# Attention and mixture-of-experts layer on eight cores: the opening staged and scheduled anew

## The chip, the cores and the metric

One Trainium2 chip; the kernel runs on all 8 cores, each with 2 of the 16 sequences, with no traffic between cores. The time is device microseconds of the slowest core, the median of the runs shown. Engines: PE is TensorE (matmuls; PEld its weight loads), DVE VectorE, ACT ScalarE, POOL GpSimd, SP SyncE, which only issues DMAs here. Each engine runs its instructions in order and waits on semaphores.

## What is computed

For each sequence of 256 tokens and width 256 (16 heads of 16): layernorm; causal self-attention with projections Wq1, Wk1, Wv1, Wo1; a second attention whose queries come from the first one's output and whose keys and values come from a context; a residual; layernorm; 8 experts, of which each token takes the top 2; a residual.

```python
h = _mha(x, x, x, Wq1, bq1, Wk1, bk1, Wv1, bv1, Wo1, bo1, causal=True)
out = _mha(h, encoder_k, encoder_v, Wq2, bq2, Wk2, bk2, Wv2, bv2, Wo2, bo2, causal=False)
...
x = x + _L0_xattn_ref(_layernorm(x, axis=-1), ctx_1024, ctx_1024, ...)
x = x + _L0_ffn_ref(_layernorm(x, axis=-1), W_gate, b_gate, W1, b1, W2, b2)
```

## The kernel before

**Numbers.** fp32 operands are kept as two fp32r parts, a high part (ACT copies) and a low part (DVE or POOL subtracts). A product is high x high, high x low, low x high. Each weight is loaded raw and split so: `weight_high` on ACT, `weight_low` on DVE or, for those in `POOL_SPLITS`, on POOL.

**Stacks.** A score matmul contracts 64 rows per head: 16 elements times 4 blocks (`BLOCKS`). The projections of queries and keys are evacuated from PSUM into staging tiles (`staging_q`; `staging_k`, which lies in the place of two later weights) as copies of high and low parts, and small SBUF-to-SBUF DMAs interleave the blocks into `stack_q` and `stack_k`. In `stack_k` the fourth block is a row of -1, which pairs with the row maxima written later into `stack_q`, so that the second score pass ("shifted", T) comes out as score minus maximum. Before, POOL sets all of it by memsets straight into `stack_k` (`set_minus`: zeros, then -1; twice per sequence), and the three other blocks are moved by 6 DMAs per sequence and layer (`fill_keys`, L331); queries go in 4 DMAs of 256 KB for the first layer (`BOTH_HALVES`) and 8 of half size for the second (`fill_queries`). All of these are issued by SP.

**Order.** The whole kernel is one list of ticks, written by hand. A tick has at most one score head S (two matmuls, then row maxima on DVE) and one shifted head T (two matmuls, exp on ACT, causal mask on POOL); `JOBS_AT` places the other products, named by job: `xt` transposed x, `q1 k1 v1 q2 k2 v2` projections (number 2q + half for q and k), `fold`/`foldb` the product of Wo1 with Wq2 and its bias, `mt` transposed row maxima, `hd`/`ot` the heads, `wo`, `ht`, gate and expert jobs. S heads are at ticks 0 to 7, 9 to 16, 17 to 24, ...; T starts at tick 13. A unit is a layer and sequence of 16 heads: units 0 and 1 are the first layer. `LATE` jobs are evacuated a tick later on ACT and DVE; `SPLITS_AT`, `LOADS_AT`, `CTX_SPLIT`, `LN1_STATS`, `LN1_NORM` place weight splits, weight loads, the context's split and the second sequence's layernorm. Three PSUM banks rotate over the jobs, so PE waits for the evacuation of the third job back.

**Opening.** SP issues x 0, bias, all constants, weight pair Wq1/Wk1, x 1, pair 2, three rows, fold weights, context, pair 3. PE runs 12 matmuls on zeros (`WARM_UP`), then waits for the constants. POOL's `root` (power -0.5) reads its exponent from the constants. ACT's first `exponent` waits for both context splits, since exp writes over their raw data.

## Time and profile before

| | |
|---|---|
| runs | 175.58, 174.87, 174.60 us; median 174.87 |
| profiled execution, slowest core | span 172.7 us, 3379 instructions |
| spans of the eight cores | 168.4 to 172.7 us |
| PE / DVE / ACT / POOL busy | 87% / 63% / 54% / 43% of the span |
| DMA | 16.13 MB in 15707 packets |

The span goes from the first to the last instruction of a core. Of the profiled execution only the span is shown; the runs' times have the launch around it as well, so the median stands 2.2 us above the span. A busy share is an average over stages; which engine ends a stage is read from its windows and waits.

### The profile page before, as it was taken

To read this page: it belongs to the slowest core of one execution; us is meant where nothing else is said; L and a number is where in the kernel's file an instruction comes from. 1 tells how busy PE (TensorE), PEld (TensorE's weight loads), DVE (VectorE), ACT (ScalarE), POOL (GpSimd) and SP (SyncE) were. 2 spreads that over 40 slices of the span, in tenths; PEclk is the share of its full clock that TensorE was granted. 3 is DMA by queue.
4 is the path that set the end of the run, shared out by engine and by line. 5 is a ranking of instruction groups with operands and counts; after the bars stand their busy time and mean duration, and the time that the engine had idled before them with its cause. 6 is when DMAs were issued, how large, how long until landed. Compare 5 with 4: busy or idle time off the path is not lost.

```text
span 172.7 us, 3379 instructions; the slowest of 8 cores (168.4 to 172.7 us)
## 1 busy us (share of the span) xinstructions
PE 150.5 (87%) x1200; PEld 130.4 (76%) x1200; DVE 108.4 (63%) x323; ACT 92.5 (54%) x184; POOL 75.0 (43%) x89
## 2 busy tenths in 40 slices
PE   6426978838989899999699999999999999999991
PEld 5216977726976777886486868688999999999991
DVE  0396655559798995689658977620675754753343
ACT  2024126172578688974197868679463445544530
POOL 8463990239489888471220000103523423463320
PEclk9955559995699999999999999999999999999999
DMA  4899324898632545378618000000000000010001
GB/s 90 222 263 274 123 88 72 202 270 186 191 121 85 167 127 185 78 176 260 164 31 192 23 6 0 6 2 0 4 0 0 4 2 0 15 49 0 0 0 61
DMA packets 15707, 16.13 MB, mean 93 GB/s; under 512 B 1515, under 2 KB 14539, under 8 KB 15691
## 3 DMA queue, kind: packets, MB, share of 16 engines
q1 hardware_dynamic: 15611, 15.86, 35.0%
q8 instruction: 9, 0.15, 0.4%
q10 hardware_dynamic: 80, 0.07, 0.1%
q14 instruction: 7, 0.06, 0.1%
HBM read 7.98 MB, written 0.52 MB: 49 GB/s over the span
## 4 chain that ended last, share of the span: by engine, by line
PE 68%; DVE 11%; DMA 9%; SPq 4%; ACT 3%; issue 2%; POOL 0%; ACTq 0%; DVEq 0%; POOLq 0%
PE g_bank L804 20%; PE s_bank L804 10%; PE t_bank L980 8%; PE s_bank L967 8%; PE g_bank L812 7%; PE o_bank L1001 7%; DVE res L623 4%; DMA stack_q<-staging_q 3%; DMA cst<-in_const 3%; DMA stack_k<-w_down 3%; SPq L345 2%; PE g_bank L922 2%; SPq L361 1%; ACT prob L499 1%; DVE s_bank L642 1%
## 5 line engine op out<-in xcount | busy, mean ns | idle before, releaser
L499 ACT ACTIVATE prob<-t_bank 128x384 f32<-128x384 f32 (+1 forms) x64 | 32.8, 544 | 9.7 <-PE t_bank L980 7.6
L967 PE MATMUL s_bank<-stack_k,stack_q 128*128 128x256 f32 x128 | 30.5, 326 | 7.0 <-DVE mx L642 4.5
L967 PEld LDWEIGHTS s_bank<-stack_k,stack_q 128*128 128x128 f32 x128 | 20.4, 201 | 13.5 <-issue 9.0
L980 PE MATMUL t_bank<-stack_q,stack_k 128*128 128x256 f32 x128 | 26.1, 294 | 1.5 <-DMA stack_q<-mrow 1.2
L476 POOL TENSOR_TENSOR staging_q<-raw_own,staging_q 128x512 fp32r<-128x512 f32 x10 | 12.9, 1294 | 22.6 <-ACT staging_q L560 22.5
L980 PEld LDWEIGHTS t_bank<-stack_q,stack_k 128*128 128x128 f32 x128 | 19.4, 191 | 3.8 <-ACT prob L499 1.8
L635 DVE TENSOR_REDUCE mx<-s_bank 128x2 f32<-128x512 f32 x32 | 20.7, 686 | 2.0 <-PE s_bank L967 1.5
L804 PE MATMUL g_bank<-act_t,w_up 128*128 128x256 f32 x132 | 17.5, 283 | 0.0
L804 PEld LDWEIGHTS g_bank<-act_t,w_up 128*128 128x128 f32 x132 | 16.3, 188 | 0.7 <-issue 0.4
L812 PE MATMUL g_bank<-act_t,w_att 128*128 128x256 f32 x72 | 14.0, 354 | 2.5 <-DVE act_t L664 1.5
L405 POOL TENSOR_TENSOR rstd<-rstd,cst 128x2 f32<-128x2 f32 x4 | 3.1, 773 | 29.6 <-DVE rstd L618 27.2
L1001 PE MATMUL o_bank<-prob,val 128*32 128x256 f32 (+1 forms) x256 | 15.4, 358 | 0.0
L471 POOL TENSOR_SCALAR_AFFINE_SELECT prob<-prob 128x256 f32<-128x256 f32 x32 | 13.8, 449 | 3.5 <-ACT prob L499 3.2
L812 PEld LDWEIGHTS g_bank<-act_t,w_att 128*128 128x128 f32 x72 | 12.7, 258 | 3.3 <-issue 1.9
L642 DVE CUSTOM_DVE_ANT_0 s_bank<-s_bank,cst 128x256 f32<-128x256 f32 x32 | 14.9, 465 | 0.0
L725 DVE SCALAR_TENSOR_TENSOR sums<-g_bank,wexp,sums 128x256 f32<-128x256 f32 x20 | 8.8, 479 | 8.1 <-PE g_bank L804 7.9
L639 DVE CUSTOM_DVE_ANT_0 s_bank<-s_bank,cst 128x128 f32<-128x128 f32 x32 | 9.7, 303 | 3.8 <-PE s_bank L967 3.3
L577 ACT ACTIVATE staging_q<-g_bank,bias 128x512 fp32r<-128x512 f32 x8 | 5.4, 693 | 11.8 <-PE g_bank L812 6.8
L804 PE MATMUL g_bank<-w_down,staging_q 128*128 128x256 f32 x84 | 11.2, 282 | 0.0
L476 POOL TENSOR_TENSOR o_t<-x_in,o_t 128x512 fp32r<-128x512 f32 x5 | 6.5, 1290 | 10.2 <-ACT o_t L560 10.2
L1001 PEld LDWEIGHTS o_bank<-prob,val 128*32 128x32 f32 x256 | 6.7, 109 | 4.9
L804 PEld LDWEIGHTS g_bank<-w_down,staging_q 128*128 128x128 f32 x84 | 10.4, 188 | 0.0
(146 smaller groups left out, 288.4 us busy)
## 6 DMA issues: line engine op xcount, KB each, us to landing
stack_k<-w_down SPq DMA_DIRECT2D x24, 128.0 KB, 3.4
stack_q<-staging_q SPq DMA_DIRECT2D x8, 256.0 KB, 4.7
sums<-in_w SPq DMA_DIRECT2D x4, 512.0 KB, 5.1
raw_own<-in_w SPq DMA_DIRECT2D x4, 512.0 KB, 4.6
stack_q<-staging_q SPq DMA_DIRECT2D x16, 128.0 KB, 2.7
prob<-in_watt SPq DMA_DIRECT2D x3, 512.0 KB, 8.7
x_in<-in_x SPq DMA_DIRECT2D x2, 256.0 KB, 5.4
prob<-in_ctxT SPq DMA_DIRECT2D x1, 512.0 KB, 11.0
```

Of the source, the lines that this page charges most:

```text
L471: nc.gpsimd.affine_select(out=diagonal, in_=diagonal, compare_op=ALU.is_ge, fill=0.0, base=0, pattern=[[0, 2], [1, P]], channel_multiplier ...
L476: nc.gpsimd.tensor_tensor(hid[number % HIDDEN][:, LO], relu[number % HIDDEN][:], hid[number % HIDDEN][:, HI], ALU.subtract).then_inc(hid_l ...
L499: nc.scalar.activation(prob[:, h % HALF, low:], t_bank[n % 2][:, low:], ACT.Exp, scale=HD ** -0.5) \
L635: nc.vector.tensor_reduce(mx[q][:, :, col:col + 1], s[:, :].rearrange("p (c k) -> p c k", c=2), AX.X, ALU.max).then_inc(max_done, 1)
L639: nc.vector.tensor_tensor_reduce(out=s[:, 0:P], in0=s[:, 0:P], in1=cst[:, CAUSAL + P:CAUSAL + 2 * P], scale=1.0, scalar=-3e38, op0=ALU.add ...
L642: nc.vector.tensor_tensor_reduce(out=s[:, S:2 * S], in0=s[:, S:2 * S], in1=cst[:, CAUSAL:CAUSAL + 2 * P], scale=1.0, scalar=-3e38, op0=ALU ...
L725: ins = nc.vector.scalar_tensor_tensor(out=acc[q][:, t, :], in0=g[:, t, :], scalar=wexp[q][:, t, number % E:number % E + 1], in1=before_su ...
L804: last = nc.tensor.matmul(g[:, o * D:(o + 1) * D], still[:, a, c, o * P:(o + 1) * P], moving[:, b, c, :], start=(c == 0 and a == b), stop= ...
L812: last = nc.tensor.matmul(g[:, 0:S], weights[:, a, c, o * P:(o + 1) * P], data[:, b, c, :], start=(c == 0 and a == b), stop=(c == C2 - 1 a ...
L967: return nc.tensor.matmul(s_bank[g % 2][:, c * S:(c + 1) * S], stack_q[q][:, at(h), c * P:(c + 1) * P], stack_k[q][:, at(h), h % 2, :], st ...
L980: return nc.tensor.matmul(t_bank[n % 2][:, col:col + S], stack_k[u % B][:, at(h), h % 2, c * P:(c + 1) * P], stack_q[u % B][:, at(h), :], ...
L1001: last = nc.tensor.matmul(o_bank[32 * i:32 * i + 32, lo:base + S], val[q][:, c, h, :], src, start=(c == 0), stop=(c == 1), skip_group_chec ...
```

## The change

- `staging_k` gets its fourth block, set to -1 once (`set_minus`); `fill_keys` moves all four blocks, per pair of heads p and half c: 8 DMAs of 128 KB per sequence and layer. Of `stack_k` only the halves that no DMA writes are zeroed (`set_zero`; the first one by DVE). To make a pair's rows adjacent, Wk1's and Wk2's columns are permuted in their splits (`key_columns`, two instructions each), and their biases are loaded permuted (`bias_k`, 4 DMAs).
- For the first sequence, pairs 0 and 1 are stacked in halves (`SPLIT_PAIRS`). SP issues the keys and the second halves of queries; ACT issues the first four query transfers, and also the loads of the remaining constants, one row, the fold weights and the context.
- SP's loads: x 0, identity, Wk1, Wq1 one by one, bias, bias_k, x 1, pair 2. The other rows, pair 3 and the gate weights go behind the first stacks (`REST_AT`).
- `root` takes its exponent from a memset; POOL waits for each normalisation before it goes on. Layernorm tiles are separate for the two sequences.
- `half_product` starts on the high part of its data and waits for the low part ahead of its last two matmuls.
- PE runs 20 matmuls on zeros at the start and 4 behind the first transposes.
- Places of jobs, splits and loads are set anew.

```diff
-KEY_DMAS = 2 * OFFSET
-WARM_UP = 12
+SPLIT_PAIRS = 2
+WARM_UP, KEEP_WARM = 20, 4
 JOBS_AT = {
-    -19: [("xt", 0)], -5: [("k1", 0)], -4: [("k1", 1), ("foldb", 0), ("v1", 0)], -3: [("q1", 0), ("q1", 1)],
-    -2: [("xt", 1), ("fold", 0), ("k1", 2)], -1: [("k1", 3)], 1: [("q1", 2)], 2: [("q1", 3)], 3: [("v1", 1)],
+    -9: [("xt", 0)], -8: [("q1", 0)], -7: [("k1", 0)], -6: [("q1", 1), ("k1", 1), ("fold", 0), ("foldb", 0)],
+    -5: [("xt", 1)], 1: [("v1", 0)], 3: [("k1", 2)], 4: [("k1", 3)], 5: [("q1", 2)], 6: [("q1", 3)], 7: [("v1", 1)],
     9: [("mt", 0)], 10: [("k2", 0)], 11: [("k2", 1)], 17: [("mt", 1)], 25: [("mt", 2)], 27: [("hd", 0)],
...
 SPLITS_AT = {
-    -6: [2], 0: [3], 8: [4, 5, 6], 12: [7], 15: [8], 18: [9], 20: [10], 21: [11], 27: [12], 29: [13], 32: [14],
+    -6: [2], 5: [3], 7: [4], 8: [5], 12: [6, 7], 16: [8], 17: [9], 21: [10], 22: [11], 27: [12], 29: [13], 31: [14],
...
-LOADS_AT = {-2: [3], 12: [4], 17: [5], 21: [6], 25: [7], 35: [8], 38: [9], 54: [10]}
-LN1_STATS, LN1_NORM = -5, -3
-CTX_SPLIT = (3, 5)
-GATE_SPLIT, B2_REST = 10, 13
-KEYS_FILL = (35, 56)
+LOADS_AT = {3: [3], 29: [4, 5, 6, 7], 35: [8], 38: [9], 57: [10]}
+FIRST_QUERIES = {-7: 0, -6: 1, -5: 2, -4: 3}
+LN1_STATS, LN1_NORM, REST_AT, CTX_LOAD = -9, -6, 0, -9
+CTX_SPLIT = (8, 13)
+GATE_SPLIT, B2_REST = 10, 11
+KEYS_FILL = (35, 47)
...
-            def fill_keys(u):
+            def fill_keys(u, p, halves):
...
-                sp.wait_ge(minus_set[q], 2)
+                sp.wait_ge(minus_set, 1)
+                sp.wait_ge(read["k1" if u < B else "k2"], 2 * q + halves.stop)
...
-                for r in range(OFFSET):
...
-                    for c in range(2):
-                        sp.dma_start(stack_k[q][ROWS * c + r:ROWS * (c + 1):BLOCKS, :, c, :].bitcast(F32),
-                                     staging_k[ROWS * c:ROWS * (c + 1), r].bitcast(F32)).then_inc(filled_k, DMA_INC)
+                for c in range(2):
+                    sp.dma_start(stack_k[q][ROWS * c:ROWS * (c + 1), 2 * p + halves.start:2 * p + halves.stop, c, :].bitcast(F32),
+                                 staging_k[2 * HD * p + HD * c:2 * HD * p + HD * (c + 1), :, halves, :].bitcast(F32)) \
+                        .then_inc(filled_k[halves.start][p], DMA_INC)
...
+            for p in range(SPLIT_PAIRS):
+                fill_keys(0, p, slice(0, 1))
+            for p in range(SPLIT_PAIRS, PAIRS):
+                fill_keys(0, p, slice(0, 2))
+            for p in range(SPLIT_PAIRS):
+                fill_keys(0, p, slice(1, 2))
+                fill_queries(0, p, slice(1, 2))
...
+                if tick in FIRST_QUERIES:
+                    p = FIRST_QUERIES[tick]
+                    queries_fill(act, 0, p, query_fills(0, p)[0])
...
-            def half_product(g, weights, data, o):
-                for c in range(C2):
-                    for a, b in ((HI, HI), (HI, LO), (LO, HI)):
+            def half_product(g, weights, data, o, rest_ready=None):
+                for a, b in ((HI, HI), (LO, HI), (HI, LO)):
+                    if b == LO and rest_ready is not None:
+                        pe.wait_ge(*rest_ready)
+                    for c in range(C2):
```

## Rows read from the trace of the kernel before

**Rows 1.** The page's slices, tenths, 40 slices of 4.32 us: PE busy, granted clock.
```profile
PE   6426978838989899999699999999999999999991
PEclk9955559995699999999999999999999999999999
```

**Rows 2.** Windows of core 0: bounds, length, busy (count) per engine, clock, DMA share, GB/s.
```profile
30.92:41.55 10.63, 7.05 (x43) 5.73 (x44) 7.31 (x38) 3.86 (x7) 5.29 (x5) 0.91 0.91 223
41.55:60.00 18.45, 16.96 (x122) 14.10 (x123) 16.48 (x82) 11.77 (x26) 14.31 (x25) 0.86 0.53 154
60.00:172.70 112.70, 106.49 (x954) 93.04 (x953) 68.50 (x177) 67.46 (x139) 36.84 (x44) 1.00 0.20 53
```

**Rows 3.** Spans of the cores.
```profile
core 3: 168.4 us, clock 0.939
```

**Rows 4.** Transposes of row maxima up to 60 us, core 0, then core 3.
```profile
L947 PE MATMUL g_bank<-cst,mx x6: 269/270/417, 41.5 to 57.8; 128*8 128x128 f32 x6
...
L947 PE MATMUL g_bank<-cst,mx x6: 269/270/421, 38.9 to 54.8; 128*8 128x128 f32 x6
```

**Rows 5.** Timeline, core 0: start, length, engine, line, tiles, count, idle before and releaser.
```profile
1.38 4.96 PE L796 MATMUL o_bank<-staging_q 128*128 128x512 f32 x12 [1.38 <-POOL staging_q L409]
...
7.31 0.69 POOL L405 TENSOR_TENSOR rstd<-rstd,cst 128x2 f32<-128x2 f32 x1 [2.38 <-DMA cst<-in_const]
...
8.04 3.75 DVE L623 TENSOR_SCALAR res<-x_in,mv,rstd 128x256 f32<-128x256 f32 x2 [2.87 <-POOL rstd L405]
...
11.94 1.09 PE L819 MATMUL g_bank<-cst,res 128*128 128x128 f32 x4 [5.60 <-DVE res L623]
...
14.53 2.90 PE L812 MATMUL g_bank<-act_t,w_att 128*128 128x256 f32 x12 [1.50 <-DVE act_t L664]
...
19.05 3.21 DVE L623 TENSOR_SCALAR res<-x_in,mv,rstd 128x256 f32<-128x256 f32 x2
...
22.17 0.47 DVE L732 SCALAR_TENSOR_TENSOR w_down<-g_bank,bias,w_down 128x256 fp32r<-128x256 f32 x1
...
26.94 4.30 SPq L361 DMA_DIRECT2D stack_q<-staging_q  x4
...
30.92 0.71 PE L967 MATMUL s_bank<-stack_k,stack_q 128*128 128x256 f32 x4 [1.43 <-DMA stack_q<-staging_q]
...
31.47 0.87 PE L812 MATMUL g_bank<-act_t,w_att 128*128 128x256 f32 x6
...
35.64 0.69 ACT L577 ACTIVATE staging_q<-g_bank,bias 128x512 fp32r<-128x512 f32 x1 [4.91 <-DMA stack_q<-staging_q]
```

**Rows 6.** Line 623 by tile: ns min/median/max, first and last start.
```profile
L623 DVE TENSOR_SCALAR x_in<-res,mv,rstd x4: 406/410/412, 111.4 to 137.9; 128x256 f32<-128x256 f32 x4
```

**Rows 7.** Tile stack_k, its memsets on POOL.
```profile
L415 POOL MEMSET stack_k<- x4: 1798/1814/1828, 3.1 to 24.1; 64x2048 f32 x4
```

**Rows 8.** Windows of loading and stacking, columns as in rows 2.
```profile
0.00:4.00 4.00, 2.62 (x6) 2.14 (x7) 0.07 (x1) 1.28 (x1) 3.35 (x7) 1.00 0.41 82
4.00:8.00 4.00, 2.34 (x7) 1.48 (x6) 1.10 (x5) 0.00 (x0) 1.62 (x3) 1.00 0.80 203
8.00:12.00 4.00, 0.06 (x1) 0.09 (x2) 3.96 (x3) 1.15 (x2) 3.58 (x3) 0.62 1.08 291
12.00:16.00 4.00, 2.50 (x11) 2.12 (x12) 3.22 (x9) 1.12 (x2) 0.32 (x1) 0.50 0.98 259
...
28.00:32.00 4.00, 2.57 (x22) 2.40 (x21) 1.74 (x5) 2.49 (x4) 1.12 (x1) 1.00 0.88 166
32.00:36.00 4.00, 3.43 (x27) 3.02 (x26) 1.79 (x11) 0.36 (x1) 0.17 (x1) 1.00 0.88 246
```

**Rows 9.** Line 345, the key stacks: issue in ns, then landing in us.
```profile
L345 SPq DMA_DIRECT2D stack_k<-w_down x24: 550/608/757, 18.3 to 81.3; - x24
...
DMA to landing us min/median/max: 2.3/3.4/5.6
```

**Rows 10.** DMA issues up to 45 us: KB, median us to landing.
```profile
wg_raw<-in_wg SPq DMA_DIRECT2D x1, 8.0 KB, 9.5
```

More of the change, by code:

```diff
@@ L189, in build @@
         bias = sb("bias", [P, NBCOL], F32)
+        bias_k = sb("bias_k", [P, BK2 + 2 - BK1], F32)
         rows = sb("rows", [P, 3, D], F32)
@@ L289, in raw_place, with key_fills, query_fills, fills_wait @@
             return raw_pair(n // 2)[:, n % 2]
+        def key_fills(u, p):
+            return (slice(0, 1), slice(1, 2)) if u == 0 and p < SPLIT_PAIRS else (slice(0, 2),)
+        def query_fills(u, p):
+            return (slice(0, 1), slice(1, 2)) if u >= B or (u == 0 and p < SPLIT_PAIRS) else (slice(0, 2),)
+        def fills_wait(engine, filled, fills, each, u, f, p):
+            f = f if len(fills(u, p)) == 2 else 0
+            moved = [v for v in range(u + 1) if f < len(fills(v, p))]
+            engine.wait_ge(filled[f][p], each * DMA_INC * len(moved))
         def queries_wait(engine, u, f, p):
-            f = 0 if u in BOTH_HALVES else f
-            moved = [v for v in range(u + 1) if f == 0 or v not in BOTH_HALVES]
-            engine.wait_ge(filled_q[f][p], DMA_INC * len(moved))
+            fills_wait(engine, filled_q, query_fills, 1, u, f, p)
+        def keys_wait(engine, u, f, p):
+            fills_wait(engine, filled_k, key_fills, 2, u, f, p)
         def queries_stacked(engine, u, f):
@@ L377, in _ @@
+            for n in EARLY_SPLITS:
+                load_first(n)
+            sp.dma_start(bias[:], bcol).then_inc(bias_in, DMA_INC)
+            for f in range(PAIRS):
+                sp.dma_start(bias_k[2 * HD * f:2 * HD * (f + 1)],
+                             bcol[:, BK1:BK2 + 2].rearrange("(a e p) n -> p a e n", a=2, p=PAIRS)[f]) \
+                    .then_inc(bias_k_in, DMA_INC)
             load_x(1)
             load_weights(1)
-            sp.dma_start(rows[:], brow.partition_broadcast(P)).then_inc(rows_in, DMA_INC)
@@ L390, in _ @@
                 for q in range(B):
                     if KEYS_FILL[q] == tick:
-                        fill_keys(unit("B", q))
+                        for p in range(PAIRS):
+                            fill_keys(unit("B", q), p, slice(0, 2))
                 if B2_REST == tick:
@@ L567, in evacuate @@
                     if name in ("q1", "q2"):
-                        if u and (f == 0 or u - 1 not in BOTH_HALVES):
+                        if u and (f == 0 or u > B):
                             queries_stacked(act, u - 1, f)
+                        if u == 1 and f == 0:
+                            for p in range(SPLIT_PAIRS):
+                                queries_wait(act, 0, 1, p)
                         if name == "q2" and number == 0:
```

291 lines of the change are left out of this document (177 added, 114 removed), and 27 rows, old and new, of tables (JOBS_AT, LATE).

## The prediction

> **What bounds the kernel now.** I read the page's slices first: TensorE (PE) and its granted clock are both low in the first ten slices (43 us), after that nearly all are eights and nines at full clock [rows 1]. The windows make that a sum: from 30.92 to 41.55 us PE works 7.05 of 10.63 us, from 41.55 to 60 us 16.96 of 18.45, from 60 us to the end 106.49 of 112.70; the DMA engines' share goes from 0.91 to 0.53 to 0.20 [rows 2]. So the part behind 41.55 is bound by PE's own work and the part ahead of it by a chain of waits. 41.55 is the first transpose of row maxima ("mt" 0, tick 9); at that point both kernels have the same jobs behind them (both normalised inputs, all first-layer keys, queries and values, the folded weight, eight score heads) and the same list to come. The other cores support reading the time as "mt 0 plus a constant": core 3 reaches mt 0 at 38.9 and ends at 168.4, core 0 at 41.5 and ends at 172.7 [rows 3, 4]; behind mt 0 they need 129.5 and 131.2. What is saved ahead of mt 0 passes through nearly one to one.
>
> The timeline of the opening [rows 5] gives the chain. x is there at 3.93, its statistics are done at 5.2, but GpSimd's power waits for the constants (landed 7.2). VectorE's two normalisations then take 3.75 us beside GpSimd's memsets, against 0.41 each later in the kernel [rows 6]; a memset is at 1.8 [rows 7]. Transposes at 11.94, first product at 14.53, at half clock; the second one's key tail at 22.17, since VectorE sat in the other sequence's normalisation (19.05 for 3.21); queries only after that, their stack DMAs from 26.94, first scores at 30.92. Then ScalarE waits until 35.64 for the queries' stack, and the score ticks run to 41.55.
>
> **The change, part by part.**
>
> *Loads.* Ahead of the first weights the queue now holds x and the identity (256 + 64 KB); K and Q weights come as 256 KB each, where before the weights came as a 512 KB pair behind bias and 197 KB of constants. The rates are 82 GB/s to 4 us, 203 to 8, 291 to 12, 259 to 16 [rows 8]: 0.33, 1.14, 2.30, 3.34 MB in all. 0.58 MB (x, identity, K) is there between 5.2 (by the windows) and 6.5 (a queue that starts as slowly as before's slices at 5 to 6 us); I take 6. Q, at 0.84 MB, 6.5 to 8: 7.5. The four new bias_k transfers are tiny; the nearest rows are a key transfer's least landing time, 2.3 us, and the 8 KB of gate weights, 9.5 us at the end of a full queue [rows 9, 10]. Issued by about 5, behind only Q, I take 8, near the first; the far end would be 14.5 and cost 4.5 us, since ScalarE and VectorE both wait for it before anything else.
>
> *Normalisation.* The power no longer waits for constants; GpSimd's memsets ahead of it (three that are a quarter as long or less, and one of 1.8 [rows 7]) end by about 4. Root 5.2 to 5.9, then GpSimd waits for the normalisation, so it costs 2 x 0.41: 6.8 instead of 11.8. VectorE's new half memset starts at once; its price is not in the trace, bounds 0 and GpSimd's 1.8 to twice that; up to 3.1 us it ends ahead of x. WARM_UP 20: the twelve took 4.96, about 0.41 each [rows 5]; at that rate twenty end at 9.6, at the doubled rate of a risen clock from about 6 us on at 8; transposes end then 0.5 to 1 later, at 8.5 to 10.5.
>
> *ScalarE ahead of the ticks.* K's high part in two strided instructions: 0.69 is the row for one of 128x512 [rows 5], at most twice that; 6 to 7. Q 7.5 to 8.2. Then it issues three DMAs (constants, one row, fold), 0.6 each by SP's rows [rows 9]: 10.0. First copy of x transposed 10.0 to 10.7, VectorE's low part to 11.4. So the long warm-up is covered by ScalarE's issues; without that cover it would cost up to 1. First product from 10.7 (before: 14.53), since it waits for the high part alone; its last two matmuls wait for 11.4.
>
> *Products.* Six matmuls took 0.87 us at full clock; twelve 2.90 at half, so six 1.45 [rows 5]. q1 0, k1 0, q1 1, k1 1: 11.7, 12.5, 13.3, 14.1 at full, 16.2 at half. ScalarE's 0.69 and VectorE's 0.47 per piece [rows 5], with ScalarE's first stack DMA between, give the low parts of q1 0 at 12.8, k1 0 at 13.6, q1 1 at 15.1, k1 1 at 15.8. V's, the second sequence's products and the fold no longer stand in front. Fold needs 2.4 MB loaded: 13 to 14; with it, its 1 us and the transposes of x 1, PE is free for scores at about 16.5.
>
> *Stacking.* Before, six key DMAs of 128 KB followed by four query DMAs of 256 KB, on SP alone. Now 4 blocks instead of 3: 1 MB of keys instead of 0.77, so 12 key transfers (8 of 64 KB, 4 of 128) and 2 query halves on SP, 4 queries on ScalarE. SP issues at 0.6 each [rows 9]: from 13.6 to 16 the first halves of pairs 0 and 1, to 18.4 pairs 2 and 3, to 22 the second halves. ScalarE's issues (0.6 each, or 1.07 as the four of 256 KB took 4.30 [rows 5]) stand at about 13, 15.5, 16.5 and 17.5; behind each is queued the next copy, so each delays k1 1's and the fold's evacuation by one issue. First pair landed 2.3 to 3.4 us later [rows 9]: first scores at 16.5 to 17, 14 us sooner. But the whole 2 MB must also land: in the two windows in which the kernel before stacked, the 16 engines moved 166 and 246 GB/s at a share of 0.88 [rows 8], mean 206. From 2.4 MB at 13.7 us, the rest of first loads and the stacks are 2.6 MB: 12.7 us, so 26.4. Ends: 25 (issue-bound, last issue 22 plus 3) and 29 (166 GB/s).
> Here the Trainium skill speaks against the change: "DMA: Bandwidth & Descriptors", Rules for kernel authors, says of two transfers to disjoint partition halves that they serialise and of several issuing engines that they save only sequencer time. That agrees with taking one shared rate for both queues; what strict one-after-another would give is the second rival.
>
> *Ticks 0 to 9.* k1 2's copy on ScalarE waits for all of unit 0's keys (its staging), q1 2's for the queries: 26.4, then four copies of 0.69 with VectorE's 0.47 behind, 29.2 to 29.5; PE has three banks and so waits for them. VectorE's work for these ticks, maxima and all, was 7.31 us before [rows 2] and hides under the transfers from 17 to 29. mt 0 at 29.5 (28 to 32.5) instead of 41.55: **12.0 us saved**.
>
> *Behind mt 0.* 131.2 us stay [rows 2]. The clock was down in slices 10 and 11 (39 to 47 us) after PE had idled between scores [rows 1]; PE now idles at 17 to 27 too, so I expect the same and take nothing. Unit 1's stacks (again 2 MB, plus 1.3 MB of rows and two weight pairs that SP now issues before them) need 3.3 / 0.206 = 16 us from 26.4: 42.4. Ticks 17 to 23, which want them pair by pair, fall at 38 to 44 (mt 0 plus the 8.5 to 14 us of before): about **1 us lost**, 0 to 4. GpSimd's large memsets fall from eight of 1.8 us [rows 7] to three plus VectorE's half: GpSimd is not on the path there. V's low split moves to GpSimd, behind its zero memsets that end at about 18, for tick 1: hidden by the transfers. The context splits of ticks 8 and 13 end just ahead of k2 at tick 10 and ahead of v2. Pairs 4 to 7 load behind tick 11 in one row, each waiting for the split that frees its place; DMA has a share of 0.20 from 60 us on [rows 2]. Keys of units 2 and 3 move 8 x 128 KB each instead of 6, in the same idle. The late reordering acts on 6.2 us of PE idle behind 60 us [rows 2]: 0, with plus or minus 1.
>
> **Sum.** The profiled execution spans 172.7; the runs' median, 174.87, lies 2.2 above, which I keep. 172.7 - 12.0 + 1.0 = 161.7, plus 2.2 is **163.9 us**; its own range, by the ends above, 161 to 167.5.
>
> **Rivals.**
> 1. *Contention or ScalarE's queue makes the opening land later.* bias_k late, half clock through the products (2.1), 166 GB/s: mt 0 at 33 to 37, time 167.5 to 171.5, say 169. For it: four DMA issues now sit between ScalarE's copies, and eight cores load at once. Against: the queue is shorter than before's.
> 2. *Slower: key transfers do not overlap.* Each now reads 16 partitions where it read 64. Were the 14 SP transfers to end one after another, at 2.3 us each [rows 9], the last lands at 13.6 + 32.2 = 45.8, mt 0 at 48.9, the time at 48.9 + 131.2 + 2.2 = 182.3. It turns to slower once unit 0's last stack lands behind 38. Against: query transfers read 32 partitions and four of them with other traffic took 8.6 us together (26.94 to 35.5 [rows 5]).
> 3. *The gain is handed back at tick 17.* Unit 1's stacks 4 us late: 167 to 168. For it: DMA becomes the bound of the first 40 us, at 0.91 share already [rows 2].
> 4. *The clock stays up.* If mt 0 to tick 17 runs at full clock, half of 5.4 us comes back: 161.
> 5. *The change doesn't do what it says*: the zero matmuls and reordering only move the wait for DMA, which sets mt 0 as before: 174 to 175.
>
> **Chances.** Forecast 0.55, rival 1 0.15, rival 2 0.06, rival 3 0.11, rival 4 0.10, rival 5 0.03. The range takes in the forecast's, rivals 3 and 4 and most of 1: 160 to 170.5. A difference within 0.5% is about what a measurement of this kernel can't tell from none. Faster 0.91, same 0.03, slower 0.06.
>
> **What would show it.** Normalisations at 0.41 each and transposes before 10.5; first product near 10.7; first scores near 17; a wait of ScalarE for stack_k until about 26; mt 0 near 29.5, and 131 to 132 us behind it. Wrong if unit 0's last stack lands behind 30, if PE waits over 2 us for stacks of unit 1, or if the stretch behind mt 0 grows.

## The result, and the profile after

The changed kernel takes **181.36 us** (median of 4 runs, 180.46 to 184.11) where the kernel before takes 175.12 beside it: a ratio of **1.0341, 95% interval 1.0293 to 1.0388**. It is slower; 163.9 with a range of 160 to 170.5 was forecast, so sign and size are both wrong. (Ratios are taken from undisturbed runs alone; where a run had too few of them, only medians are given.)

The cores of the profiled execution, which answer to [rows 3]: span and mean granted clock.

```profile
core 0: 176.2 us, clock 0.952
...
core 2: 178.7 us, clock 0.943
...
core 5: 172.5 us, clock 0.960
core 6: 178.4 us, clock 0.941
```

The page's slices of the kernel after (core 2, 4.47 us each), against [rows 1]:

```profile
PE   6980993965949999699878999999999989999992
...
PEclk9997597599686999999999999999999999999999
```

Windows of core 2, against [rows 2], the bounds now at its own row maxima 0 (38.0 us): bounds, length, then busy (count) of PE, weight load, DVE, ACT, POOL, then clock, DMA share, GB/s.

```profile
23.30:38.00 14.70, 11.47 (x69) 10.67 (x68) 9.12 (x41) 4.47 (x8) 1.67 (x2) 0.77 0.68 175
38.00:60.00 22.00, 15.85 (x111) 12.82 (x110) 16.09 (x75) 13.12 (x28) 15.51 (x25) 0.84 0.61 151
60.00:178.70 118.70, 109.52 (x967) 95.41 (x965) 69.20 (x186) 67.81 (x141) 39.09 (x47) 1.00 0.24 59
```

PE was idle for 1.5 of 18.5 us behind row maxima 0 before; now for 6.15 of 22.0, and 9.2 us behind 60 us where it was 6.2.

To find where an early gain goes, the same points are read from all eight cores' timelines and the median of each taken: first scores (S0), the k-th transpose of row maxima (mt k), the first shifted head (T0), the first expert product (w1), the core's end. This table is worked out, so it isn't a view of the profile; the kernels whose stages the text compares have a line each, and the text below refers to it as **the table**. Where the text gives a stretch between two points for a pair of kernels, it can be the median of the cores' own stretches, which differs from the table's difference by a tenth or two.

```
            S0    mt0   T0    mt1   mt2   mt3   mt4   mt5   mt6   w1     end
before      30.1  40.3  44.6  48.2  56.0  63.5  78.6  88.6  97.5  113.4  171.1
after       23.4  36.2  43.8  47.8  56.2  64.4  81.2  91.7  100.6 116.6  176.0
b_new_late  29.4  40.1  44.7  48.0  55.0  62.9  78.0  86.6  95.5  111.4  169.8
e_fold_late 20.3  34.1  43.0  46.5  55.4  63.3  80.4  91.0  100.3 116.3  175.4
e_ctx_fold  20.1  33.4  41.6  45.5  54.1  61.9  79.0  89.8  99.3  115.3  174.4
e_ctx_res   20.1  33.3  41.4  45.1  53.2  61.0  79.4  89.9  98.9  114.9  174.2
e_all       20.6  33.8  42.2  45.9  53.3  61.2  79.1  89.7  98.6  114.6  173.2
b_four      28.5  39.2  43.6  47.1  54.8  62.4  77.5  88.2  97.1  113.0  171.0
b_pairs     31.2  40.9  45.4  48.4  57.7  65.2  81.2  92.3  101.3 117.2  174.9
e_wide2     21.2  34.4  42.9  46.3  54.5  62.4  77.6  87.6  96.6  112.5  171.0
e_wide      26.1  39.0  45.0  48.5  56.3  64.3  79.3  88.9  97.9  113.8  172.2
b_best      27.5  38.5  43.1  46.6  53.6  61.5  76.6  85.4  94.3  110.2  168.6
```

The first scores come 6.7 us earlier, mt 0 only 4.1, T0 0.8, and at mt 2 nothing is left. Then comes a loss that no step of the opening explains: mt 3 to mt 4 takes 16.8 us for 15.1, mt 4 to mt 5 10.5 for 10.0, and w1 to the end 59.4 for 57.7. So there are three questions: why mt 0 isn't at 29.5, why its gain is gone by T0, and what makes the kernel slower behind that.

**The opening of core 2**, timeline of the kernel after, against [rows 5] (start, length, engine, line, tiles, count, idle before and releaser):

```profile
6.71 0.73 DVE L717 TENSOR_SCALAR res<-x_in,mv,rstd 128x256 f32<-128x256 f32 x2 [0.90 <-POOL rstd L450]
...
7.93 0.60 PE L923 MATMUL g_bank<-cst,res 128*128 128x128 f32 x4
...
8.71 0.46 ACTq L656 DMA_DIRECT2D prob<-in_watt  x1
...
10.03 3.52 PE L916 MATMUL g_bank<-act_t,w_att 128*128 128x256 f32 x24 [0.58 <-ACT act_t L595]
...
18.19 3.75 PE L982 MATMUL g_bank<-prob 128*128 128x256 f32 x8 [4.63 <-DMA prob<-in_watt]
...
23.32 0.72 PE L1079 MATMUL s_bank<-stack_k,stack_q 128*128 128x256 f32 x4
...
23.66 1.21 ACTq L355 DMA_DIRECT2D stack_q<-staging_q  x2
...
30.52 0.77 PE L1079 MATMUL s_bank<-stack_k,stack_q 128*128 128x256 f32 x2 [3.06 <-issue]
```

Up to 13.5 us PE goes as planned, products at full clock even. Then the fold weights, with only the context behind them in ScalarE's loads, land at 18.05, 9.3 us after their issue; PE's products wait for them ahead of the scores and then run at half clock, and ScalarE's two query transfers of pairs 2 and 3 stand behind the fold's evacuation, so the scores stop again until 30.52.

The loads themselves came slower than before. Core 2 of the kernel after, windows against [rows 8], columns as above:

```profile
8.00:12.00 4.00, 3.40 (x23) 2.70 (x22) 3.17 (x9) 1.71 (x3) 1.41 (x3) 1.00 1.06 174
12.00:16.00 4.00, 1.56 (x12) 1.28 (x11) 2.58 (x6) 2.47 (x5) 2.64 (x3) 0.96 0.77 89
```

That is 174 and 89 GB/s where [rows 8] has 291 and 259; the other cores had 192 to 232, then 95 to 251. By 16 us core 2 had moved 2.2 MB instead of core 0's 3.3 before. No run tests why.

**Between mt 0 and T0**, same view, later on core 2:

```profile
37.89 1.15 ACT L554 ACTIVATE w_att<-raw_own 128x512 fp32r<-128x512 f32 x2 [1.18 <-PE g_bank L906]
...
41.05 0.95 PE L916 MATMUL g_bank<-act_t,w_att 128*128 128x256 f32 x6 [2.42 <-POOL act_t L507]
...
42.31 1.36 ACT L649 ACTIVATE w_down<-g_bank,bias_k 128x512 fp32r<-128x512 f32 x2 [2.48 <-DMA stack_k<-w_down]
...
51.17 0.63 ACT L554 ACTIVATE w_up<-raw_own 128x512 fp32r<-128x512 f32 x1 [2.96 <-DMA raw_own<-in_w]
```

PE waits for the context's low part (line 507), whose high part now stands on ScalarE behind the split of pair 3; ScalarE then waits for a key transfer of the unit before, and at tick 16 for a weight pair that SP issued only at 45.15, behind the stacks.

**Between mt 3 and mt 4**, core 4, far from the opening: SP's issue of unit 2's keys, and what ScalarE and PE wait for.

```profile
59.03 6.10 SPq L383 DMA_DIRECT2D stack_k<-w_down  x8
...
69.16 0.69 ACT L649 ACTIVATE w_down<-g_bank,bias_k 128x512 fp32r<-128x512 f32 x1 [2.81 <-DMA stack_k<-w_down]
...
70.42 0.86 PE L916 MATMUL g_bank<-act_t,w_att 128*128 128x256 f32 x5 [1.65 <-DVE w_down L828]
```

The next key copy goes into the same staging, so it waits until the last of the eight transfers is done; before, six were issued in 3.90 us from 59.41 and the copy, at 66.72, didn't wait for them.

### The profile page after: what moved, and what is told of

Same layout as the page of the kernel before. It is cut to its first block, busy times and chain, and to the rows that moved or that the text cites. A ratio compares the mean times of both kernels' runs of the same rounds, so it can differ in the third digit from the quotient of the medians.

```text
span 178.7 us, 3475 instructions; the slowest of 8 cores (172.5 to 178.7 us)
## 1 busy us (share of the span) xinstructions
PE 153.5 (86%) x1212; PEld 132.6 (74%) x1212; DVE 104.4 (58%) x324; ACT 92.9 (52%) x186; POOL 67.3 (38%) x88
## 4 chain that ended last, share of the span: by engine, by line
PE 55%; DMA 16%; SPq 12%; issue 6%; DVE 4%; ACT 3%; POOL 1%; ACTq 0%; DVEq 0%
PE g_bank L906 18%; DMA prob<-in_watt 8%; PE s_bank L906 8%; SPq L383 8%; PE s_bank L1079 6%; PE t_bank L1092 6%; PE o_bank L1113 6%; DMA stack_k<-w_down 4%; DMA raw_own<-in_w 3%; SPq L355 2%; PE g_bank L982 2%; DVE mx L731 2%; PE g_bank L916 2%; PE g_bank L1031 1%; ACT w_down L649 1%
## 5 line engine op out<-in xcount | busy, mean ns | idle before, releaser
L569 ACT ACTIVATE prob<-t_bank 128x384 f32<-128x384 f32 (+1 forms) x64 | 32.9, 543 | 10.7 <-PE t_bank L1092 9.2
L1079 PEld LDWEIGHTS s_bank<-stack_k,stack_q 128*128 128x128 f32 x128 | 21.6, 210 | 12.1 <-issue 9.1
L906 PE MATMUL g_bank<-act_t,w_up 128*128 128x256 f32 x156 | 20.4, 285 | 0.0
L906 PEld LDWEIGHTS g_bank<-act_t,w_up 128*128 128x128 f32 x156 | 19.3, 191 | 0.7 <-issue 0.4
L916 PE MATMUL g_bank<-act_t,w_att 128*128 128x256 f32 x72 | 12.6, 323 | 4.8 <-POOL act_t L507 2.4
L916 PEld LDWEIGHTS g_bank<-act_t,w_att 128*128 128x128 f32 x72 | 11.1, 225 | 5.8 <-issue 2.6
L625 ACT ACTIVATE raw_own<-g_bank,bias 128x256 f32<-128x256 f32 x18 | 7.5, 470 | 10.8 <-PE g_bank L906 9.4
L906 PE MATMUL g_bank<-w_down,staging_q 128*128 128x256 f32 x96 | 12.8, 285 | 0.0
L649 ACT ACTIVATE w_down<-g_bank,bias_k 128x512 fp32r<-128x512 f32 x8 | 5.5, 690 | 13.1 <-PE g_bank L916 7.7
L906 PEld LDWEIGHTS g_bank<-w_down,staging_q 128*128 128x128 f32 x96 | 12.0, 191 | 0.0
L450 POOL TENSOR_TENSOR rstd<-rstd,power 128x2 f32<-128x2 f32 x4 | 2.8, 696 | 21.5 <-DVE rstd L712 21.5
```

The costliest lines, as they stand in the source:

```text
L569: nc.scalar.activation(prob[:, h % HALF, low:], t_bank[n % 2][:, low:], ACT.Exp, scale=HD ** -0.5) \
L906: last = nc.tensor.matmul(g[:, o * D:(o + 1) * D], still[:, a, c, o * P:(o + 1) * P], moving[:, b, c, :], start=(c == 0 and a == b), stop= ...
L916: last = nc.tensor.matmul(g[:, 0:S], weights[:, a, c, o * P:(o + 1) * P], data[:, b, c, :], start=(c == 0 and a == b), stop=(c == C2 - 1 a ...
L1079: return nc.tensor.matmul(s_bank[g % 2][:, c * S:(c + 1) * S], stack_q[q][:, at(h), c * P:(c + 1) * P], stack_k[q][:, at(h), h % 2, :], st ...
```

## The experiments

Names with e_ start from the changed kernel, names with b_ from the kernel before.

**Are the places behind tick 9 to blame?** Once in each direction: e_old_late puts back before's job, split, load and output places from tick 9 on; b_new_late puts the new ones into the kernel before.

```
-POOL_SPLITS = {3, 5, 6, 7, 8, 9, 10, 13, 15, 17, 18, 19}
+POOL_SPLITS = {3, 5, 6, 7, 8, 9, 10, 13, 14, 16, 17, 18, 20}
-    -6: [2], 0: [3], 8: [4, 5, 6], 12: [7], 15: [8], 18: [9], 20: [10], 21: [11], ...
+    -6: [2], 0: [3], 8: [4, 5, 6], 12: [7], 16: [8], 17: [9], 21: [10], 22: [11], ...
```

> The changed kernel with its opening kept, and from tick 9 on the places of jobs, values, weight splits, the last weight load, the second key fill and the late evacuations of the kernel before. By medians over the eight cores, from the fourth transpose of row maxima (mt 3) to the fifth the change takes 1.6 us more than before, and from the first expert product to the end 1.8 more. Theory 'places': the new late places cost this by themselves, so this runs 3 to 3.5 us faster than the changed kernel (178 us), with both stretches as before. Rival 'opening': the places suit the new opening and the loss is handed down from its stacks and loads: no faster than 181, mt 3 to mt 4 unchanged.

> The mirror image: the kernel before with its own opening, and the change's places from tick 9 on. Theory 'places': 3 to 3.5 us slower than before (178.5). Rival 'opening': within 1 us of before (175 to 176).

Measured: e_old_late 182.24 us (179.83 to 190.83) against 174.78. Its runs lie too far apart to tell a gain of 1 us, but nothing shows the 3 to 3.5 us expected. The mirror image is clear: b_new_late 173.58 against 174.78, ratio 0.9948 [0.9908, 0.9988]: mt 4 to mt 5 falls from 9.9 to 8.6 us, and w1 to the end grows by 0.7. The places by themselves are not the cause; they gain about 0.5%.

**Fold weights out of the way** (e_fold_late): fold and its bias at tick 8, so that no product waits for them ahead of the scores.

```
-    ... -6: [("q1", 1), ("k1", 1), ("fold", 0), ("foldb", 0)],
+    ... -6: [("q1", 1), ("k1", 1)],
-    9: [("mt", 0)], ...
+    8: [("fold", 0), ("foldb", 0)], 9: [("mt", 0)], ...
```

> The changed kernel with the two fold products moved from tick -6 to tick 8. In the changed kernel TensorE waits 4.6 us for the fold weights, which land at 18.1, then scores begin at 23.3, and the query transfers of pairs 2 and 3, queued on ScalarE behind the fold's copy, are issued at 23.7. Theory 'in-order queues': scores begin at 17 to 18, those transfers are issued by 17, mt 0 comes at 30 to 32 instead of a median of 36.2; how much of the 4 to 6 us reaches the end is limited by what binds next: by this theory unit 1's stacks start as much earlier and the total falls 3 to 5 us (177). Rival 'transfers': unit 0's stacks are bound by the bytes, mt 0 gains under 2 us, total 180 to 181.

Measured: 181.52 us, 1.0346 [1.0279, 1.0413]. By the table first scores come 3.1 us earlier, mt 0 2.1 earlier, the profile's end 0.6 earlier, and the time is where it was. What holds it now, core 4:

```profile
13.04 9.95 SPq L383 DMA_DIRECT2D stack_k<-w_down  x10
...
20.11 1.20 PE L1079 MATMUL s_bank<-stack_k,stack_q 128*128 128x256 f32 x4 [5.73 <-DMA stack_k<-w_down]
...
26.98 1.26 ACT L649 ACTIVATE w_down<-g_bank,bias_k 128x512 fp32r<-128x512 f32 x2 [11.43 <-DMA stack_k<-w_down]
...
35.18 1.15 ACT L554 ACTIVATE w_att<-raw_own 128x512 fp32r<-128x512 f32 x2 [4.56 <-DMA raw_own<-in_watt]
```

SP needs 9.95 us to issue ten key transfers, about 1 us from one to the next where 0.6 was assumed; the first score waits until 20.1, ScalarE until 26.98 for all of unit 0's keys (26.4 was forecast), and then until 35.18 for pair 3, which SP issues behind the stacks.

**Weight splits of ticks 16 to 22 three ticks later** (e_split_late), since ScalarE waits there for pair 4:

```
-    ... 16: [8], 17: [9], 21: [10], 22: [11],
+    ... 19: [8], 20: [9], 24: [10], 25: [11],
```

> The changed kernel with the weight splits of ticks 16, 17, 21, 22 moved three ticks later (19, 20, 24, 25). On its slowest core the fifth weight pair is issued at 45.15 behind unit 1's stack transfers and lands at 51.15; ScalarE waits 3.0 us for it at tick 16 with the exponentials queued behind. Theory 'in-order queues': that wait goes or shrinks, slowest core 1 to 3 us faster (179 to 180). Rival: the next wait (unit 1's stacks) takes its place, no change.

Measured: 182.11 us (179.17 to 186.62). No gain is to be seen, though runs so far apart don't exclude a small one; in the profile mt 1 to mt 2 is shorter by about 1.5 us and mt 2 to mt 3 longer by more.

**Tile addresses.** The profile shows a longer weight load in the same products: groups of the kernel before, then after, slowest core of each, 125 to 160 us (count, then busy us and mean ns).

```profile
L804 PEld LDWEIGHTS g_bank<-act_t,w_up 128*128 128x128 f32 x84 | 10.3, 188 | 0.3
```

```profile
L906 PEld LDWEIGHTS g_bank<-act_t,w_up 128*128 128x128 f32 x102 | 12.6, 191 | 0.3
```

The new small tiles push every tile behind them from 32 bytes past a multiple of 64 onto a multiple of 64. e_pad moves them back in the changed kernel, b_shift moves them forward in the kernel before.

```
# e_pad
-        bias_k = sb("bias_k", [P, BK2 + 2 - BK1], F32)
+        bias_wide = sb("bias_k", [P, 16], F32)
+        bias_k, power = bias_wide[:, 0:BK2 + 2 - BK1], bias_wide[:, 8:10]
-        power = sb("power", [P, 2], F32)
# b_shift
+        shift = sb("shift", [P, 8], F32)
```

> The changed kernel with one small tile (bias_k) made 40 bytes wider and the exponent tile put inside it, so that all tiles behind it start 32 bytes off a multiple of 64, as in the kernel before; in the changed kernel they start on a multiple. Nothing else differs. In the changed kernel and in both variants of it weight loads take 191 ns at the median where before and its variant have 188, and a product of 12 matmuls recurs every 1.44 us instead of 1.42. Theory 'addresses': weight loads back to 188, the stretch from the first expert product to the end 0.6 to 0.8 us shorter (58.4 to 58.6 instead of 59.2), about 1.5 us in all. Rival 'instruction stream or chip': 191 stays, no change.

> The mirror image: the kernel before with an unused tile of 32 bytes ahead of the same tiles, which puts them on multiples of 64. Theory 'addresses': weight loads 191 ns instead of 188, first expert product to the end 58.4 instead of 57.7, the whole 1 to 1.5 us slower. Rival: no change.

Measured: e_pad 180.09 us, 1.0255 [1.0193, 1.0317], its weight loads back at 188 ns; b_shift 175.88, 1.0036 [0.9999, 1.0072], its weight loads at 191:

```profile
L906 PEld LDWEIGHTS g_bank<-act_t,w_up 128*128 128x128 f32 x99 | 12.0, 188 | 0.5 <-issue 0.4
```

```profile
L805 PEld LDWEIGHTS g_bank<-act_t,w_up 128*128 128x128 f32 x84 | 10.5, 191 | 0.3
```

In both pairs the stretch from w1 to the end differs by 0.7 to 0.8 us (59.2 to 58.4, and 57.7 to 58.4, medians over cores). That is repeatable, and about an eighth of the 6.2 us that are lost. In the runs' times it is less clear: b_shift's 0.6 us (1 to 1.5 were expected) isn't told apart from none, and the intervals of e_pad and the changed kernel overlap. The 0.7 us by which the changed kernel's last stretch is longer even so are those of the late places (b_new_late), which win more than that ahead of it.

**Four blocks of keys, cut as before** (b_four): the kernel before with the -1 row in the staging, 8 transfers of 128 KB for 6, each still reading 64 partitions.

```
-KEY_DMAS = 2 * OFFSET
+KEY_DMAS = 2 * BLOCKS
-                for r in range(OFFSET):
+                for r in range(BLOCKS):
```

> The kernel before with one part of the change alone: staging_k has its fourth block, set once to -1, fill_keys moves four blocks in 8 transfers of 128 KB (each still reads 64 partitions), and GpSimd only zeroes the halves that no transfer writes. In the changed kernel the 8 key transfers of the second layer's first sequence take 6.1 us to issue where the 6 took 3.9, ScalarE then waits 2.8 us with the next key copy, and mt 3 to mt 4 grows from 15.1 to 16.9 us, mt 4 to mt 5 from 9.9 to 10.5. Theory 'key transfers': the same here, mt 3 to mt 4 at 16.5 to 17, the whole 2 to 3 us slower than before. Rival 'other causes' (permuted columns, pair order): mt 3 to mt 4 within 0.5 of 15.1, the whole within 1 us or faster by the saved memsets.

Measured: 175.11 us, 1.0009 [0.9971, 1.0048]. The sum is nothing, but it is made of two parts. In the table first scores come 1.6 us earlier and mt 3 1.1, with half of GpSimd's memsets gone and one of the rest held until the first normalisation is done; then mt 4 to mt 5, where unit 3's keys are stacked, takes 10.7 us for 9.9 and hands most of it back. So a third more bytes and transfers are not free there, but mt 3 to mt 4 stays at 15.1: number and bytes are not the cause of that stretch's loss.

**The same bytes cut by head pair** (b_pairs): b_four, but each transfer takes one pair of heads, and so reads 16 partitions and writes 64, where b_four's reads 64 and writes 16 (every fourth). SP also waits for all low parts ahead of the first transfer, where b_four sends the high parts before. The keys' columns aren't permuted for it, so its scores use wrong keys; the work is the same.

```
-                for r in range(BLOCKS):
+                for p in range(PAIRS):
...
-                        sp.dma_start(stack_k[q][ROWS * c + r:ROWS * (c + 1):BLOCKS, :, c, :].bitcast(F32),
-                                     staging_k[ROWS * c:ROWS * (c + 1), r].bitcast(F32))
+                        sp.dma_start(stack_k[q][ROWS * c:ROWS * (c + 1), 2 * p:2 * p + 2, c, :].bitcast(F32),
+                                     staging_k[2 * HD * p + HD * c:2 * HD * p + HD * (c + 1), :, :, :].bitcast(F32))
```

> The kernel before with the four-block key staging (as in the run of four blocks alone), and the 8 key transfers of each unit cut as in the change: by pair of heads, so that each reads 16 partitions (64 before) and writes 64. The columns are not permuted, so the heads get keys of the wrong rows: the keys' content is what it leaves out. In the changed kernel a key transfer of unit 2 lands 3.2 us after its issue, the last ones after 4.0, against 2.3 to 2.4 before and in the run of four blocks alone. Theory 'narrow source': the same here, 3.1 to 3.3 us each, ScalarE waits 2 to 3 us for the unit's keys with the next key copy, mt 3 to mt 4 takes 16.5 to 17 us instead of 15.1, and the whole is 3 to 4 us slower than before. Rival 'something else in the new opening': landing at 2.4, mt 3 to mt 4 at 15.1, the whole as before.

Measured: 180.3 us, **1.0237 [1.0155, 1.0318]**. Both bring the same bytes in the same number of transfers. But not all of the difference is the cut's: unit 0's first key transfer is issued 4.9 us later on core 4, b_four first, then b_pairs,

```profile
17.08 7.08 SPq L346 DMA_DIRECT2D stack_k<-w_down  x8
```

```profile
21.98 5.81 SPq L345 DMA_DIRECT2D stack_k<-w_down  x8
```

and of the 3.9 us by which the profile's end is later in the table, 2.7 are there at the first scores. What is the cut's is read in unit 2, where the wait for the low parts is long over: mt 3 to mt 4 takes 16.0 us for 15.1. DMA issues of core 4 from 55 to 75 us (KB each, median us from issue to landing), first b_four, then b_pairs:

```profile
stack_k<-w_down SPq DMA_DIRECT2D x8, 128.0 KB, 2.4
```

```profile
stack_k<-w_down SPq DMA_DIRECT2D x8, 128.0 KB, 3.2
```

In b_pairs the copy behind them waits, as in the changed kernel:

```profile
64.29 5.80 SPq L345 DMA_DIRECT2D stack_k<-w_down  x8
72.95 0.69 ACT L584 ACTIVATE w_down<-g_bank,bias 128x512 fp32r<-128x512 f32 x1 [1.30 <-DMA stack_k<-w_down]
```

Source and destination change together here, so no run says which side sets the landing. "Narrow" and "wide" below name the source for short.

**The handed-back opening.** e_ctx_fold takes e_fold_late and splits the first context at tick 2, off the wait for pair 3; e_ctx_res also splits the second at tick 8 and moves the residual's products on GpSimd from ticks 25 and 30 to 35 and 38; e_all adds e_pad's addresses.

```
-CTX_SPLIT = (8, 13)
+CTX_SPLIT = (2, 13)      # e_ctx_fold
+CTX_SPLIT = (2, 8)       # e_ctx_res, e_all
-RESIDUAL = (25, 30)
+RESIDUAL = (35, 38)      # e_ctx_res, e_all
```

> The changed kernel with the fold products at tick 8 (as in the run of that name) and the first context split moved from tick 8 to tick 2. There TensorE waited 3.6 us for that split at tick 10 (its copy stood on ScalarE behind a 4.6 us wait for the sixth weight's pair, loaded only after unit 0's stacks), and mt 0 to the first shifted head took 8.3 us against 4.2 before. Theory 'the split was put too late on ScalarE': k2 no longer waits, first shifted head 2 to 3.5 us sooner (39.5 to 41), total 178 to 179.5. Rival 'unit 1's stacks bind anyway': first shifted head sooner but mt 1 and the end unchanged (181).

> The changed kernel with the fold at tick 8, the context splits at ticks 2 and 8 (in the change 8 and 13), and GpSimd's two residual additions moved from ticks 25 and 30 to 35 and 38. In the run with the fold at 8 and the split at 2 some cores have one VectorE subtraction (low part of the twelfth weight) of 4.0 us instead of 0.7, beside GpSimd work without a gap (a split, masks, the residual, 52.4 to 56.5 us); these cores are the slow ones (mt 1 to mt 2 10.1 us against 7.8). Theory 'the shared port and GpSimd's backlog': no subtraction over 1.8 us, the spread of the cores falls from 7.7 us to 4 to 5, the slowest core and the time 2 to 3 us lower than that run (177 to 178). Rival 'the spread comes from the transfers': still cores with 179 to 180.

> The run with fold, context splits and residual moved, and the tiles put back on the addresses of the kernel before (32 bytes off a multiple of 64). If the causes add up: 1.2 to 1.5 us faster than the run without the address change, 176 to 177; what is left over before (175.2) is then the narrow key transfers. If they overlap: no faster than 177.5.

Measured: e_ctx_fold 180.04 us, 1.0278 [1.0222, 1.0335]; e_ctx_res 177.73, 1.0112 [1.0035, 1.019]; e_all 178.09, 1.0139 [1.0093, 1.0184], no better than e_ctx_res. The steps from 1.0346 (e_fold_late) to 1.0278 and from 1.0112 to 1.0139 are within the intervals; that from 1.0278 to 1.0112 isn't. e_ctx_fold gains at T0 (41.6) and loses on single cores, core 4 for one:

```profile
52.42 1.29 POOL L521 TENSOR_TENSOR w_up<-sums,w_up 128x512 fp32r<-128x512 f32 x1
...
53.01 4.04 DVE L700 TENSOR_TENSOR w_down<-sums,w_down 128x512 fp32r<-128x512 f32 x1
53.66 1.13 POOL L528 TENSOR_SCALAR_AFFINE_SELECT prob<-prob 128x256 f32<-128x256 f32 x3
54.75 1.40 POOL L484 TENSOR_TENSOR x_in<-x_in,rows 128x256 f32<-128x256 f32 x2
56.10 0.41 POOL L528 TENSOR_SCALAR_AFFINE_SELECT prob<-prob 128x256 f32<-128x256 f32 x1
...
57.85 0.36 PE L1056 MATMUL g_bank<-cst,mx 128*8 128x128 f32 x1 [3.24 <-DVE mx L738]
```

VectorE's low split, 0.69 us elsewhere, takes 4.04, while GpSimd runs from one instruction into the next; it ends at 57.05, 0.54 us behind GpSimd's last, and PE stands for 3.24 us. With the residual elsewhere no such instruction is left on any core, and the profiled cores lie between 171.2 and 175.3 us, not between 172.5 and 178.7 as in the changed kernel. The Trainium skill says in "SBUF — State Buffer", "SBUF: two separate sides", that whichever of the two engines starts first holds a shared pair of ports for its whole instruction, and that the other is fully blocked. The trace agrees in kind; here the loser was held over several of the winner's, 4.0 us in all.

**The wide source put back.** e_wide2 is e_all with before's transfers for the two second-layer units alone, and Wk2's columns in their own order; e_wide does so for all four units, so that unit 0's keys can't go in halves.

```
+WIDE = (2, 3)            # e_wide2; (0, 1, 2, 3) in e_wide
...
+                    if u in WIDE:
+                        sp.dma_start(stack_k[q][ROWS * c + p:ROWS * (c + 1):BLOCKS, :, c, :].bitcast(F32),
+                                     staging_k[ROWS * c:ROWS * (c + 1), p].bitcast(F32))
+                        continue
```

> The changed kernel with the four alterations of e_all (fold at tick 8, context splits at 2 and 8, residual splits at 35 and 38, tiles 32 bytes off a multiple of 64), and for the two second-layer units alone the key transfers of the kernel before: for each pair of heads two transfers that read 64 partitions of staging and write every fourth of stack_k (8 of 128 KB, as now), with Wk2's columns in their own order. Narrow-source theory: the wait for unit 2's keys goes, row maxima 3 to 4 take 15.1 to 15.5 us instead of 17.1, and the time is 1.5 to 2 us under e_all's 178.1: about 176. Rival (that wait comes from the places and from ScalarE's queue, whatever the source): 17 us stay and the time is 178.

> As e_wide2, with all four units' keys read from 64 partitions, no permuted columns, and unit 0's keys stacked whole (4 pairs of 2 transfers of 128 KB) and not in halves. Narrow-source theory: the first score is later than e_all's 20.6, since no half goes ahead, at 20 to 23 us, but the last key stack lands earlier, so that row maxima 0 come at 31 to 34 against 33.8, and unit 1's keys are no longer waited for; in all 1 to 3 us less than e_wide2: 173 to 175, at or under the kernel before. Rival (the opening is bound by the order of ScalarE's and SP's queues and not by the width of the source): row maxima 0 at 34 or later and a time of 176 to 178, over the kernel before.

Measured: e_wide2 **175.02 us, 0.9923 [0.9882, 0.9963]**; e_wide 176.22, 1.0047 [1.0011, 1.0084]. e_wide2 takes 3.1 us off e_all by the medians, 3.8 by the ratios, where 1.5 to 2 were expected, and is the first version with the new opening that lies under the kernel before: by 0.8%, or by 0.4% if the medians of all runs are taken (175.02 against 175.76). It is the cleanest test of the cut, since only the cut, and with it the order of Wk2's columns and bias, differs from e_all. Its unit 2 on core 4:

```profile
54.98 5.74 SPq L389 DMA_DIRECT2D stack_k<-w_down  x8
63.09 0.69 ACT L658 ACTIVATE w_down<-g_bank,bias 128x512 fp32r<-128x512 f32 x1 [0.80 <-DMA stack_k<-w_down]
```

The issue is hardly shorter than the 6.10 us of the changed kernel; the landing is (2.3 us for 3.2, medians over the cores), and the wait falls from 2.81 to 0.80. In the table mt 3 to mt 4 is 15.2 us again, as in b_four. e_wide shows the other side: it keeps 15.0 there, yet first scores come at 26.1 instead of 21.2 and mt 0 at 39.0 instead of 34.4. The rows of e_wide2, then of e_wide (core 0) tell why:

```profile
21.68 1.19 PE L1088 MATMUL s_bank<-stack_k,stack_q 128*128 128x256 f32 x4 [7.27 <-DMA stack_k<-w_down]
```

```profile
26.64 1.19 PE L1085 MATMUL s_bank<-stack_k,stack_q 128*128 128x256 f32 x4 [11.40 <-DMA stack_k<-w_down]
```

Cut by rows, no pair is complete until the last of the eight transfers has landed; cut by pairs, the first scores can start with one pair's half. In the opening, where PE waits for the first pair, the narrow cut with its halves wins; in units 2 and 3, where ScalarE waits for the staging to be free, it loses. The expectation for e_wide missed that.

**The best parts on the kernel before** (b_best): the new late places, the root's exponent from a memset with GpSimd quiet during both normalisations, and each product's low data part last.

```
-                for c in range(C2):
-                    for a, b in ((HI, HI), (HI, LO), (LO, HI)):
+                for a, b in ((HI, HI), (LO, HI), (HI, LO)):
+                    if b == LO and rest_ready is not None:
+                        pe.wait_ge(*rest_ready)
+                    for c in range(C2):
...
-                nc.gpsimd.tensor_tensor(rstd[:], rstd[:], cst[:, POWER:POWER + 2], ALU.pow)
+                nc.gpsimd.tensor_tensor(rstd[:], rstd[:], power[:], ALU.pow)
```

> The kernel before with three parts of the change that the runs so far don't blame: its places from tick 9 on (173.6 against 174.8 when alone), the root's exponent from a memset with GpSimd idle during each normalisation, and half_product starting on the high part. By the timeline of before: transposes at 7.5 to 8 instead of 11.9, first product at 12 to 12.5 (now bound by the weights' splits, landed at 9.8) instead of 14.5, so 1.5 to 2 us less ahead of mt 0: 171.5 to 172.5. Rival: unit 0's stacks are bound by the transfers ahead of them in the queue, mt 0 unchanged: 173.6.

Measured: 172.74 us against 175.19, **0.9804 [0.9741, 0.9867]**, the fastest of the study and just over the 171.5 to 172.5 expected. Its normalisation and transposes (core 0):

```profile
5.98 0.73 DVE L629 TENSOR_SCALAR res<-x_in,mv,rstd 128x256 f32<-128x256 f32 x2 [0.88 <-POOL rstd L408]
6.86 0.63 PE L827 MATMUL g_bank<-cst,res 128*128 128x128 f32 x4 [0.45 <-DVE res L629]
11.01 2.93 PE L820 MATMUL g_bank<-act_t,w_att 128*128 128x256 f32 x12 [3.52 <-DVE w_att L612]
```

## Why the prediction was wrong, step by step

The forecast for the profile was 29.5 us to mt 0 and 132.2 behind it; on the slowest core it was 38.0 and 140.7. Each half missed by 8.5 us. The first takes away most of the gain, the second makes the kernel slower.

- **Loads of the first weights, Normalisation, ScalarE ahead of the ticks: near enough.** Normalisations end at 7.44 (6.8 forecast), transposes at 7.93, even ahead of the 8.5 to 10.5 forecast, first product at 10.03 (10.7). The last bias_k was in at 8.6 on core 2 (8 forecast), while ScalarE was still issuing its loads, until 9.17; it went on at 9.29.
- **Products: wrong in one line.** "Fold needs 2.4 MB loaded: 13 to 14" took the rates of [rows 8] over; from 8 to 16 us core 2 had 174 and 89 GB/s, and the fold weights landed at 18.05. The 4.63 us that PE waited, and the half clock of the 3.75 us behind, put the first scores at 23.3 and not at 16.5 to 17. Without that (e_fold_late) they still came at 20.3: SP needed about 1 us an issue and not 0.6, and the first pair 7 us from its issue at 13.04 and not 2.3 to 3.4.
- **Stacking: the keys' time came near, the place it frees was wrong.** Unit 0's last key landed by 26.98 in e_fold_late (26.4 forecast); in the changed kernel the query transfers behind the fold's evacuation were issued only at 23.66. But "four copies of 0.69 with VectorE's 0.47 behind" up to mt 0 left out what else stood on those queues: pair 3's wait, query transfers behind the fold's evacuation, two copies' turns. mt 0 came at 34.1 there, 36.2 in the changed kernel, 38.0 on its slowest core: 3.6 us less than the 41.55 of before's slowest core, not 12.0.
- **"The context splits of ticks 8 and 13 end just ahead of k2": wrong.** A step moved onto ScalarE's queue behind a wait that the sum hadn't looked at: pair 3 is waited for on ScalarE (4.56 us in e_fold_late), and PE waits 2.42 us for the split behind it on core 2. mt 0 to T0 grew from 4.3 to 7.6 us; e_ctx_fold brought T0 forward by 2.2 us in all, 1.4 of them by the context split.
- **"131.2 us stay behind mt 0, +1.0 lost": the step that decided.** They became 139.8 (medians) and 140.7 on the slowest core. 3.3 us of it lie between mt 0 and T0. With both context splits moved mt 0 to T0 still is 8.1 to 8.5 in e_ctx_res, e_all and e_wide2: in e_wide2 on core 0, ScalarE waits 4.41 us for pair 3, then 3.29 for unit 1's keys, PE 1.42 for its queries. That is rival 3, the gain handed back, but ahead of T0 at tick 13 and not at tick 17, and in good part by pair 3's load and not unit 1's stacks. The DMA engines were busier there than before, 0.86 of the time for 0.71: core 4, windows from 20 to 44 us, first before, then e_wide2 (columns as above).

```profile
20.00:44.00 24.00, 18.80 (x100) 16.79 (x100) 15.05 (x58) 9.39 (x16) 13.11 (x13) 0.72 0.71 168
```

```profile
20.00:44.00 24.00, 19.12 (x119) 17.90 (x120) 15.97 (x77) 9.84 (x18) 9.18 (x13) 0.86 0.86 211
```

- **"Keys of units 2 and 3 move 8 x 128 KB each instead of 6, in the same idle": wrong, and the largest single part of the loss.** The term was put at nothing. Cutting these two units' keys as before takes 2.2% off (e_all 1.0139, e_wide2 0.9923). A transfer that reads 16 partitions and writes 64 lands in 3.2 us where one that reads 64 and writes 16 lands in 2.4, and the staging's next copy waits for the last. The Trainium skill bears on it in "SBUF — State Buffer", "Door 1: The DMA port swizzle": what a transfer gets depends on how many of 16 ports its partitions reach, four for 16 partitions, eight for 64, about 104 and 196 GB/s. For 128 KB an estimate from that page is 1.26 against 0.67 us, 0.6 apart; the rows show 0.8, in the direction of that rule for the source. The prediction weighed another page, on overlap, and used one rate for both cuts. The larger number of transfers isn't free either: 0.8 us at mt 4 to mt 5 in b_four.
- **Rival 2** named the narrow source and a time near the result, 182.3. Its mechanism isn't what happened: the transfers do overlap, at SP's issue pace, and unit 0's last one was there at 27 and not at 45.8. Nor in unit 2, whose eight were done within 10.1 us of the first issue (59.03 to 69.16, core 4), where one after another at 2.3 us they would take 18.4. That its 182.3 lies near the result is luck.
- **The late reordering, "0, plus or minus 1":** right, b_new_late gains 0.5%, about 0.9 us.
- **What no term held:** the tile addresses (0.7 to 0.8 us), and VectorE held up by GpSimd (cores 1 and 6 of the changed kernel each have one split of 4.4 us, at 50 us, near where e_ctx_fold's core 4 has its 4.04; core 2, the slowest one profiled, has none).

Taken off one after another the ratios are 1.0341, then 1.0278 (fold, first context), 1.0112 (second context and residual), 1.0139 (addresses, not told apart from nothing here), 0.9923 (wide source in the second layer). That last kernel has the new late places too, and b_new_late, with them alone, stands at 0.9948: the new opening itself is worth nothing that these runs tell apart. The profiles show 2.0 us of e_wide2's gain at mt 3 to mt 4 and 0.5 at mt 4 to mt 5; the medians lie 3.1 apart, and where the rest is isn't settled. Nor is what the second context split and the residual are worth each by itself, as they were moved in one run.

## What to carry to other kernels

An earlier start is worth what the next shared resource lets through: follow the gain past each later point where an engine waits for the same DMA queue, and don't carry a "constant rest" over. When transfers are cut another way, look at the partitions on both of their sides and ask who waits for the last one and who for the first; one cut can serve the opening and another the steady part. And a job moved to another engine's queue costs what the jobs ahead of it wait for.
